# Two values products issued back to back in every second step of an attention pipeline, with the maxima units placed on both sides of the pair

**Trace summary.** One profiled execution on the slowest core, in us unless ns is written; L12 is line 12 of the kernel. 1 busy time (PEld: TensorE's weight loads), 2 busy tenths in 40 slices (PEclk: granted clock), 3 DMA queues, 4 the chain that ended last, 5 costly groups with the idle time before them and its releaser, 6 DMA issues. The chain is left out here.

```text
span 934.4 us, 16036 instructions
## 1 busy us (share of the span) xinstructions
PE 793.1 (85%) x4958; PEld 331.7 (35%) x4959; DVE 644.0 (69%) x1365; ACT 471.4 (50%) x588; POOL 179.7 (19%) x336
## 2 busy tenths in 40 slices
PE   5504999998999997559999999899999999970695
PEld 3201344443444434321233333233333332160685
DVE  2904888876878833739888888788888886052364
ACT  1400166564565574320566666566666667920342
POOL 2300102110110201420101010010001011045387
PEclk9955599999999999765899999999999999975798
DMA  7244022102101000250020101010201000462221
GB/s 170 50 110 144 4 52 53 32 22 55 33 21 53 3 1 10 68 144 25 2 52 3 52 1 52 3 52 2 52 2 52 1 1 2 131 180 73 77 88 30
DMA packets 32563, 45.80 MB, mean 49 GB/s; under 512 B 6811, under 2 KB 25388, under 8 KB 31332
## 3 DMA queue, kind: packets, MB, share of 16 engines
q1 hardware_dynamic: 30276, 40.35, 15.9%
q0 software_dynamic: 1600, 3.36, 1.1%
q10 hardware_dynamic: 608, 1.07, 0.5%
HBM read 28.74 MB, written 12.93 MB: 45 GB/s over the span
## 5 line engine op out<-in xcount | busy, mean ns | idle before, releaser
L894 DVE TENSOR_REDUCE a_maxima<-mx 128x1 f32<-128x512 f32 (+3 forms) x896 | 514.0, 627 | 131.7 <-PE mx L750 76.2
L877 ACT ACTIVATE a_probs<-st 128x1024 f32<-128x1024 f32 x448 | 394.4, 931 | 318.3 <-PE st L760 185.1
L747 PE MATMUL mx<-ks,qs 96*128 96x512 bf16 (+3 forms) x896 | 322.8, 389 | 62.0 <-issue 47.9
L760 PE MATMUL st<-qs,ks 128*128 128x512 bf16 (+3 forms) x896 | 253.9, 360 | 1.7 <-ACT a_probs L877 1.5
L777 PE MATMUL po<-a_probs,vst 128*32 128x512 f32 (+3 forms) x1792 | 219.3, 562 | 0.6 <-ACT a_probs L877 0.6
L747 PEld LDWEIGHTS mx<-ks,qs 96*128 96x128 bf16 x896 | 82.0, 99 | 316.0 <-DVE a_maxima L894 207.3
L706 POOL TENSOR_TENSOR a_mparts<-a_mrows,a_zeros 16x128 bf16<-16x128 f32 x32 | 14.2, 444 | 594.4 <-DVEq L910 594.4
L760 PEld LDWEIGHTS st<-qs,ks 128*128 128x128 bf16 x896 | 84.7, 98 | 85.2 <-ACT a_probs L877 21.5
L777 PEld LDWEIGHTS po<-a_probs,vst 128*32 128x32 f32 x1792 | 35.4, 108 | 82.7 <-issue 71.6
L750 PE MATMUL mx<-mask_qk,identb 128*128 128x128 bf16 x256 | 58.3, 237 | 0.0
L763 PE MATMUL st<-mask_kq,identb 128*128 128x128 bf16 x256 | 50.7, 220 | 0.0
(11 more groups left out here) (158 smaller groups left out, 522.6 us busy)
## 6 DMA issues: line engine op xcount, KB each, us to landing
qs<-parts_q SPq DMA_DIRECT2D x48, 192.0 KB
ks<-parts_k SPq DMA_DIRECT2D x48, 192.0 KB
w<-in_L_ffn_w SPq DMA_DIRECT2D x8, 512.0 KB, 7.8
parts_q<-a_probs SPq DMA_DIRECT2D x12, 256.0 KB, 4.8
parts_k<-a_probs SPq DMA_DIRECT2D x12, 256.0 KB, 5.1
slots<-no_token SPq DMA_DIRECT2D x1, 2955.5 KB, 12.1
moe_taken<-slots SPq DMA_DIRECT2D x23, 128.5 KB, 2.2
qs<-nothing SPq DMA_DIRECT2D x1, 1536.0 KB
```

The source lines that it names most:

```text
L747: mm = nc.tensor.matmul(ring[bank][:, 0:w], qs[0:MROW, slot, qb // QPC, j, qb % QPC * P:qb % QPC * P + P], ks[0:MROW, slot, j, ck * CH:ck ...
L760: mm = nc.tensor.matmul(st[pair][:, jj, 0:w], ks[:, slot, j, kb * P:kb * P + P], qs[:, slot, qc, j, q0:CH], start=True, stop=not diagonal)
L877: nc.scalar.activation(probs[:, (2 * h + pair) % PROBS, :, 0:w], st[pair][:, :, 0:w], ACT.Exp).then_inc(exp_done, 1)
L894: nc.vector.tensor_reduce(maxima[:, slot, qb // QPC, QPC * j + qb % QPC, ck:ck + 1], ring[bank][:, 0:w], X, ALU.max).then_inc(ring_read, 1)
```

**Timings so far.**

| what | before |
|---|---|
| time, median of 3 runs | 936.1 us (934.19 to 937.49) |
| profiled execution: its own time (its span) | 934.4 us |
| TensorE (PE) busy | 793.1 us (85%) |
| VectorE (DVE) busy | 644.0 us (69%) |
| ScalarE (ACT) busy | 471.4 us (50%) |
| reductions of the units, L894 | 896 instructions, 514.0 us busy |
| exponentials, L877 | 448 instructions, 394.4 us busy |
| values products, L777 | 1792 instructions, 219.3 us busy |
| mean granted TensorE clock | 0.900 |

**Task.**

```python
# first layer: causal, over 1024 tokens, with LoRA weights and rotary positions
scores = jnp.einsum('bhqd,bhkd->bhqk', q, k) / jnp.sqrt(jnp.float32(dh))
scores = jnp.where(causal[None, None], jnp.float32(-1000000000.0), scores)
attn = jax.nn.softmax(scores, axis=-1)
out = jnp.einsum('bhqk,bhkd->bhqd', attn, v)
x = _layernorm(x + out_projected, axis=-1)
# second layer: not causal, then the experts
attn = jnp.einsum('bhnd,bhmd->bhnm', q, k) * (1.0 / np.sqrt(DK))
attn = jax.nn.softmax(attn, axis=-1)
y = jnp.einsum('bhnm,bhmd->bhnd', attn, v)
x = x + _moe_mlp(_layernorm(x, ln2_w, ln2_b), gate_w, gate_b, w1, w2)
```

**Patch.** In a step with odd `h` no values product is issued, and the units are 0 and 1 ahead of the first scores pair, 2 between the pairs and 3 behind them. In a step with even `h` the units are 0 ahead of the scores, 1 between the pairs, 2 and 3 behind them, and then come the values products of the two steps before it, one behind the other. The last two values products of an iteration fall into step 0 of the next iteration, and those of the last iteration stand behind the loop.

```diff
                 unit(0)
-                scores(it, slot, h, 0)
-                unit(1)
-                scores(it, slot, h, 1)
-                unit(2)
-                if h > 0:
-                    values(it, slot, h - 1)
-                elif not is_int(it, 0):
-                    values(it - 1, (slot - 1) % SLOTS, NS - 1)
-                unit(3)
+                if h % 2 == 1:
+
+                    unit(1)
+                    scores(it, slot, h, 0)
+                    unit(2)
+                    scores(it, slot, h, 1)
+                    unit(3)
+                else:
+                    scores(it, slot, h, 0)
+                    unit(1)
+                    scores(it, slot, h, 1)
+                    unit(2)
+                    unit(3)
+                    if h > 0:
+                        values(it, slot, h - 2)
+                        values(it, slot, h - 1)
+                    elif not is_int(it, 0):
+                        values(it - 1, (slot - 1) % SLOTS, NS - 2)
+                        values(it - 1, (slot - 1) % SLOTS, NS - 1)
...
             run_steps(pe, step)
+            values(NIT - 1, (NIT - 1) % SLOTS, NS - 2)
             values(NIT - 1, (NIT - 1) % SLOTS, NS - 1)
```

**Forecast.** TensorE sets the pace and feeds nobody during a pair, then waits on ScalarE's chain, with the ring nearly as tight. Losses of 20 us with units, 6 us at the end and 5 us causal led to 965 us, range 948 to 980.

**Effect.** The kernel now needs 4.3% more time.

The changed kernel takes 976.2 us, the median of 4 runs (975.13 to 977.96), against 936.8 us (934.19 to 938.33). The ratio is 1.0426, with a 95% interval of 1.0409 to 1.0444. The profiled execution has a span of 975.3 us at a mean granted clock of 0.905, so 40.9 us are to be found against the span of before, at a clock that has not fallen.

A forecast was written before the change was run, and what follows sets the result against it.

The forecast's parts named there:

- The chain through ScalarE: Second attention, behind a pair: exponentials start at 1.16 us, even step's second scores about 3.16; two steps about 6.0, not 5.67.
- The ring of three banks: Second attention, behind a pair: fifth reduction ends at 3.5 us, then the eighth unit can go; nearly the same bound.
- The pair saves 0.1 to 0.2 us: At each joined pair of values products: joining saves TensorE 0.1 to 0.2 us of filling and switching.
- Twenty us for 57 pairs with units: Second attention, steps with maxima units: some 57 pairs lose 0.35 us each, 20 us in all.
- Six us at the end: End without units: ScalarE, already busy 33.5 of 40 us, is starved by a 1.9 us pair; some 6 us lost.
- About plus 5 us for the causal attention: Causal attention, bound by TensorE with more room on ScalarE: wide steps lose, narrow ones gain, about plus 5 us.

**Why the prediction was right in direction and somewhat short in size.**

The prediction said 965 us, with 980 as its upper end; 976.2 was measured. Its three terms (20 us in steps with maxima units, 6 at the end, 5 in the causal attention) add up to 31 us, which is 967 us. Counted from the first scores of an attention, they measured 20.0, 6.7 and 14.4 us: nearly all that was missing is in the third.

*The main cause is the joining of two values products: for about 1.9 us TensorE feeds neither ScalarE nor VectorE, and between two pairs it then waits for them.* With the joining alone, and the maxima units where they had been, the kernel took 967.6 us; with the new places of the units alone it took 938.1 us. With the exponentials and the reductions both halved, two steady steps took 5.43 us, less than the 5.67 us of the kernel before. What the pair costs is therefore the waits, and nothing in the products themselves.

*The chain through ScalarE, reckoned at about 6.0 us for two steps: right.* Counted from the first maxima unit behind a pair of values products, the first exponential was put at 1.16 us and the even step's second scores at 3.16 us; the trace has 1.16 and 3.15 us, and 5.98 us from pair to pair. With half of the exponentials these two steps fell to 5.74 us; with half of the reductions they stayed at 5.97 us. So in the changed kernel ScalarE's chain sets the steady pace. The new places of the units are what brings it to the front: with the old places and the pair two steps took 5.85 us, and there TensorE waited for VectorE.

*The ring of three banks, which the maxima units fill and VectorE empties, as nearly the same bound: right.* It showed at 5.74 us as soon as the exponentials were halved. The two bounds lie so close that lifting one of them gives back only 0.24 of the 0.55 us that lie between 5.98 and 5.43.

The Trainium skill, "Trainium Kernel Development and Optimization", section Best Practices, says that "consistent bubbles can mean SBUF/PSUM ran out". This trace agrees: all eight PSUM banks are taken (four for scores, three for the ring, one for the outputs), and the bubbles in every second step (0.36 and 0.58 us in front of a load of weights) each wait for a pair of them to be read. No run here gives the scores or the ring another bank.

*The pair saves 0.1 to 0.2 us: somewhat too little.* It saves 0.24 us. The products save 0.14 us (1.86 against twice 1.00), and there is one entry fewer into the values products: from the last unit to the first values product it takes 0.31 us, from unit to unit 0.22. The Trainium skill, "TensorEngine Tiling (Array Packing)", section Key Properties, says that changing the tiling mode drains TensorE. The values products use 128x32 tiles, and the units and scores next to them all 128 columns; the 0.09 us agree with that. Between the two the type also changes from bf16 to float32, and no run separates the one from the other.

*Twenty us for 57 pairs with units: about right, for a mixture that was not foreseen.* Three of four gaps lost 0.31 us. The fourth, in which TensorE transposes the finished outputs into a bank of the ring and VectorE normalises them from there, lost 0.68 us (7.10 against 6.42). A stretch of 8 steps thus lost 1.6 us, and 14 such stretches make 22 us. From the first scores to the last unit it was 20.0 us (358.6 against 338.6), since a wait that comes once had cost the kernel before 1.8 us more.

*Six us at the end, where no units are left: right.* Two steps there take 5.03 us against 4.17 before, and from the last unit to the last values product it takes 38.2 us against 31.5. ScalarE, which bound that part with TensorE, now runs dry behind every pair. End of the changed kernel (timeline):

```profile
833.24 1.92 PE L777 MATMUL po<-a_probs,vst 128*32 128x512 f32 x16
...
835.74 3.77 ACT L888 ACTIVATE a_probs<-st 128x1024 f32<-128x1024 f32 x4 [1.26 <-PE st L760]
...
837.73 0.60 PE L760 MATMUL st<-qs,ks 128*128 128x512 bf16 x2 [0.23 <-ACT a_probs L888]
838.27 1.92 PE L777 MATMUL po<-a_probs,vst 128*32 128x512 f32 x16
```

*About plus 5 us for the causal attention: this is the step that failed.* It was given no chain of its own, only that wide steps lose and narrow ones gain. Its values products span 12.0 us more, and the first of them came 2.8 us later; counted from the first scores it took 265.6 us instead of 251.2, that is 14.4 us more: 10.1 up to the last maxima unit and 4.3 behind it.

Up to the last unit it took 224.6 us before and 234.7 in the changed kernel; with half of the reductions this was 220.6 and with half of the exponentials 230.2 us. So both bounds cost time there, that of VectorE the more. Behind the last unit it took 26.6 us before and 30.9 in the changed kernel; with half of the reductions it stayed at 30.9, and with half of the exponentials it was 26.3 us. That part is the wait for ScalarE, as at the end of the second attention.

About a third of what an iteration lost comes from a placement that the prediction did not look at: the change leaves these output transposes in even steps, so that they now stand right behind the pair. There the ring is empty, and VectorE must do its two normalising instructions before it gets a unit. In the causal attention the transposed maxima follow in the same gap. With the output transposes one step earlier an undisturbed iteration of 12 causal steps took 32.99 us, against 33.47 in the changed kernel and 32.00 before.

**What to carry to other kernels.**

An engine that runs in program order is also the feeder of all the others: joining two of its long products saves its own switching (0.24 us here), but opens a hole as long as both (1.9 us here), which the buffers of the engines behind it must bridge, and here they did not. Before joining work, follow one round trip from the first product behind the hole to the product that needs its consumer's buffer back, for each consumer, and add the hole: if any trip is longer than the present period, the kernel gets slower, however much slack the busy shares show. Places that were harmless before (here the units in front, and transposes behind the joined work) must be reckoned anew, since the same order that costs 0.24% with single products costs 9 us with pairs.

**What the runs showed that was not expected.**

Halving a reduction's columns gave 22.8 us ahead of the attention steps, in stretches that the change does not touch. From 90 to 105 us VectorE was busy 14.81 of 15 us in the changed kernel, at a granted clock of 0.50 (1.2 GHz); with the half reductions it was busy 13.67 us, at 1.00 (2.4 GHz). So the maxima that run ahead are a target of their own, but how much of the gain is due to the reductions and how much to the clock was not separated.

With the output transposes moved, one stretch of 8 steps in the second attention took 31.57 us, where its neighbours take 24.76 (starts of the output transposes). In it TensorE waits 3.04 us for nothing that the profile shows, ahead of a unit at 615.49 us, and 2.0 us ahead of a scores product. The kernel before has such a wait too (2.83 us at 600.67), with its stretch at 28.03 against 23.44 us. The surplus is 6.8 us with the transposes moved and 2.8 us in the changed kernel (27.83 against 25.03), and so 4 us of the gain in this stage went there. Behind these waits the granted clock is lower for a while: 0.50 from 616 to 620 us with the transposes moved and 0.58 from 601 to 605 us in the kernel before, whereas in the changed kernel it stays at 1.00 in the stretch of its surplus. The causal attention has one such stretch too (5.1 us above its neighbours before, 6.6 in the changed kernel, 4.5 with the transposes moved).

What the engine waits for was not tried. The packets on the instruction queue point one way: in the second attention those of 16 KB otherwise start some 13 to 21 us apart, but in the kernel before two start at 597.79 and 601.14 us, and with the transposes moved three at 612.83, 615.93 and 620.23 us. It may thus be a wait for instructions; that is not shown.
